# Second attention written out batch by batch, with value tiles of 32 columns and three sets of query and key tiles

## The chip, the cores and the metric

The kernel runs on one core of one Trainium2 chip. The metric is the device time of one execution in microseconds (us). One more execution was recorded by the hardware profiler; all times of single instructions are from that one.

## What is computed

Two layers run over 8 batches of 128 rows by 256 columns. Each layer is a cross attention against a context, and then a mixture of experts; the second layer's attention is what the change is about:

```python
qh = (q @ Wq.T).reshape(N, S_, HEADS, HEAD_DIM).transpose(0, 2, 1, 3)      # 32 heads of 8
kh = (k @ Wk.T).reshape(N, S_, GROUPS, HEAD_DIM).transpose(0, 2, 1, 3)     # 8 groups
vh = (v @ Wv.T).reshape(N, S_, GROUPS, HEAD_DIM).transpose(0, 2, 1, 3)
kh = jnp.repeat(kh, GROUP_HEADS, axis=1)                                   # 4 heads a group
vh = jnp.repeat(vh, GROUP_HEADS, axis=1)
score = jnp.einsum('bhqd,bhkd->bhqk', qh, kh) / math.sqrt(HEAD_DIM)
attn = jax.nn.softmax(score, axis=-1)
out = jnp.einsum('bhqk,bhkd->bhqd', attn, vh)
out = out.transpose(0, 2, 1, 3).reshape(N, S_, EMBED)
return out @ Wfc.T + bfc
...
x = x + _L1_xattn_ref(_layernorm(x, axis=-1), ctx_2048, ctx_2048, ...)
x = x + _L1_ffn_ref(_layernorm(x, axis=-1), ...)
```

## The kernel before

Each engine has a program of its own, written out by hand, and semaphores tie them together. An engine takes its instructions strictly in that order, so the order in the code is the order of the work. The stages follow each other: first attention, routing, first experts, second attention (in the trace from about 243 to 413 us), second experts.

The second attention handles one batch in a step. POOL gathers the rows that the first experts made (`GATHERS`: batches 0 and 1, then 2 and 3, then 4 to 7) and DVE adds them to `X` (`combine`, L1356). For each batch DVE normalises the rows (`rows`, `lb`), PE turns them (`turn_rows`, L727), ACT copies them (`copy_rows`, `nT`), PE makes the queries (`queries`, L734), and ACT and DVE put them into the tile `qs` as a high part (`query_high`, L1035, four instructions) and a low part (`query_low`, L1373, four instructions). SP copies the high part to other partitions by DMA (`repeat_high`). POOL spreads the keys and values of a batch into `km` and `vb` (`spread`).

The scores are made twice. PE makes them with the query rows as partitions (`score`, L746, eight of 128x512, in banks 0 and 1), DVE takes maxima from them (`maxima`, L1383, eight), splits these in two (`split_maxima`, L1395 and L1397), PE turns them (`turn_maxima`, L752) and DVE writes them as extra rows of `qs` (`shifts`, L1403, two). Then PE makes the scores with the keys as partitions and the maxima already subtracted (`by_key`, L761, eight, banks 2 and 3), ACT takes exponentials (`exponentials`, L1055, eight, two tiles `eb`), and PE multiplies them with the values (`weigh`, L769). For each of the 8 groups `vb` has 128 columns, which put that group's value sums into its 8 of the lower 64 partitions of a bank, and the sums of its exponentials into the same 8 of the upper 64; all eight groups add up in one bank. ACT copies the sums (`sums`, L1042, tile `den`), DVE takes 128x256 reciprocals and multiplies (`normalise`, L1411, L1415, tile `on`), PE projects (`project`: a bias matmul of one row, L774, and two matmuls, L776), and DVE adds to `X` and takes statistics (`residual`, L1422, L1426).

Six of the eight steps run in a loop of two steps with two sets of every tile. In the step of batch b PE works on the last five groups of b, on the scores of b+1, on the queries of b+2 and on the first three groups of b+1; the projection of b is in the same step. After the last batch the rows are normalised once more (`norm_rows` into `L`, L1178) and turned (L605) for the second experts.

These lines of PE's step show how single groups of weights stand among the scores:

```python
for g in range(3, GROUPS):
    if g + 1 < GROUPS:
        by_key(i, s, g + 1)
    weigh(i, s, g)
    if ahead >= 1 and g < 6:
        score(*nxt, 2 * (g - 2))
        score(*nxt, 2 * (g - 2) + 1)
```

## Time and profile before

| | us |
|---|---|
| median of three runs | 710.2 (709.64 to 712.31) |
| the profiled execution, its own time | 710.88 |
| span of that execution, first to last instruction | 709.0 |
| PE busy | 606.2 (86%) |
| DVE busy | 387.4 (55%) |
| ACT busy | 210.5 (30%) |
| POOL busy | 63.5 (9%) |

The profile's span is the time between the first and the last instruction; the execution's own time has 1.9 us more around it. Busy shares are averages over stages with different limits. A matmul's busy time runs to the modelled end of its result, and the next one is already streaming by then, so the spacing of matmuls says what each costs, and not the sum of their busy times. An f32 matmul stands in the trace as two records.

### The profile page before, as it was taken

The numbers are of one execution on the slowest core, as the hardware profiler recorded it, in microseconds if no ns is written. First come the engines' busy times: TensorE is split into PE (matmuls) and PEld (weight loads), VectorE is DVE, ScalarE is ACT, GpSimd is POOL, SyncE is SP. The second block draws the span as 40 slices with busy tenths as digits, with TensorE's granted clock in tenths as the row PEclk, the third lists the DMA queues.
The fourth block names the chain that finished last, engine by engine and source line by source line (L and its number), as shares of the span: only waits on it lengthen the run. The fifth ranks groups of instructions, "written<-read, shape, count | busy, mean of one in ns | idle before, by whom it ended". The sixth has DMA issues, their size and how long they took to land. (4 is left out here: it accounts for less than half of the span.)

```text
span 709.0 us, 8533 instructions
## 1 busy us (share of the span) xinstructions
PE 606.2 (86%) x2728; PEld 472.9 (67%) x2728; DVE 387.4 (55%) x793; ACT 210.5 (30%) x411; POOL 63.5 (9%) x71
## 2 busy tenths in 40 slices
PE   4878539898989436999999687999999999999996
PEld 3766339898989323544444264888888888888885
DVE  4865401111111066677777564777667776767775
ACT  3631302222322123444444532222222222222221
POOL 4000720000000271111111010000000000000000
PEclk9966859999999755999999998999999999999999
DMA  9900641636360110000002004333443334443331
GB/s 286 340 1 1 223 170 59 271 121 268 134 260 19 38 40 24 9 7 7 7 7 74 1 0 104 104 104 107 133 118 109 104 104 108 134 120 104 104 105 59
DMA packets 30355, 72.46 MB, mean 102 GB/s; under 512 B 5176, under 2 KB 19895, under 8 KB 29314
## 3 DMA queue, kind: packets, MB, share of 16 engines
q1 hardware_dynamic: 25666, 67.05, 29.7%
q10 hardware_dynamic: 3136, 2.95, 1.3%
q0 software_dynamic: 1536, 2.26, 1.0%
q8 instruction: 8, 0.13, 0.1%
q14 instruction: 9, 0.07, 0.0%
HBM read 61.07 MB, written 12.06 MB: 103 GB/s over the span
## 5 line engine op out<-in xcount | busy, mean ns | idle before, releaser
L849 PE MATMUL bank<-xts,pws 128*128 128x512 f32 x792 | 190.3, 389 | 3.1 <-DVE sg L1515 3.1
L849 PEld LDWEIGHTS bank<-xts,pws 128*128 128x128 f32 x792 | 148.5, 188 | 34.7 <-DVE sg L1515 3.9
L860 PE MATMUL bank<-its,pws 128*128 128x512 f32 x396 | 100.4, 389 | 0.6 <-DVE its L1524 0.6
L860 PEld LDWEIGHTS bank<-its,pws 128*128 128x128 f32 x396 | 74.2, 188 | 16.4 <-DVE its L1524 1.0
L677 PE MATMUL bank<-xsT,ew 128*128 128x192 f32 x352 | 73.1, 333 | 5.5 <-DVE xsT L1332 5.5
L769 PE MATMUL bank<-eb,vb 128*128 128x512 f32 x128 | 69.1, 624 | 9.6 <-ACT eb L1055 9.3
L688 PE MATMUL bank<-hh,ew 128*128 128x192 f32 x352 | 72.1, 329 | 0.4 <-ACT hh L1006 0.2
L1006 ACT ACTIVATE hh<-bank,ew 128x192 f32<-128x192 f32 x88 | 36.9, 421 | 114.4 <-PE bank L677 114.4
L1475 DVE TENSOR_TENSOR pws<-pw,pws 128x768 fp32r<-128x768 f32 x33 | 31.6, 958 | 65.1 <-ACT pws L1095 65.1
L1095 ACT ACTIVATE pws<-pw 128x768 fp32r<-128x768 f32 x33 | 27.9, 846 | 127.4 <-DMA pw<-in_pairs 127.4
L677 PEld LDWEIGHTS bank<-xsT,ew 128*128 128x128 f32 x352 | 60.0, 193 | 6.6 <-issue 3.5
L1121 ACT ACTIVATE sg<-bank 128x512 f32<-128x512 f32 x66 | 38.9, 591 | 78.1 <-PE bank L849 78.1
L688 PEld LDWEIGHTS bank<-hh,ew 128*128 128x128 f32 x352 | 59.7, 191 | 1.9 <-ACT hh L1006 1.9
L1055 ACT ACTIVATE eb<-bank 128x512 f32<-128x512 f32 x64 | 37.1, 596 | 65.6 <-PE bank L761 64.8
L1515 DVE TENSOR_TENSOR sg<-sg,bank 128x512 f32<-128x512 f32 x66 | 45.0, 681 | 12.4 <-DMA wb<-rwT_d 9.4
L1383 DVE TENSOR_REDUCE mxs<-bank 128x4 f32<-128x512 f32 x64 | 41.1, 685 | 11.0 <-PE bank L746 10.8
L1524 DVE TENSOR_TENSOR its<-sg,its 128x512 fp32r<-128x512 f32 x66 | 45.7, 693 | 2.3
L1517 DVE TENSOR_TENSOR sg<-sg,wb 128x512 f32<-128x512 f32 x66 | 45.7, 692 | 2.3
L1332 DVE COPY xsT<-bank 128x384 f32<-128x384 f32 x8 | 4.5, 558 | 76.7 <-PE bank L670 76.4
L746 PE MATMUL bank<-km,qs 96*128 96x512 f32 x64 | 33.9, 599 | 7.3 <-DVE qs L1373 4.5
L769 PEld LDWEIGHTS bank<-eb,vb 128*128 128x128 f32 x128 | 23.2, 196 | 24.1 <-ACT eb L1055 11.5
L761 PE MATMUL bank<-qs,km 128*128 128x512 f32 x64 | 33.2, 539 | 1.9 <-DVE qs L1403 1.9
(213 smaller groups left out, 572.8 us busy)
## 6 DMA issues: line engine op xcount, KB each, us to landing
ew<-in_experts SPq DMA_DIRECT2D x8, 2822.5 KB, 9.4
wb<-rwT_d SPq DMA_DIRECT2D x66, 256.0 KB, 4.3
pw<-in_pairs SPq DMA_DIRECT2D x33, 384.0 KB, 3.4
slot_x<-yg SPq DMA_DIRECT2D x1, 3456.0 KB, 12.5
slot_y<-yg SPq DMA_DIRECT2D x1, 3456.0 KB, 23.1
xs<-slot_x SPq DMA_DIRECT2D x8, 128.0 KB, 9.0
slot_y<-ys ACTq DMA_DIRECT2D x8, 128.0 KB, 3.7
qs<-qs SPq DMA_DIRECT2D x8, 128.0 KB, 2.2
```

Of the source, the lines that this page charges most:

```text
L677: mm = pe.matmul(bank[4 + q % 2][:, 0:SLOTS], ew[:, w, at:at + P], xsT[w][:, k, :], start=(k == 0), stop=(k == KC - 1))
L688: mm = pe.matmul(bank[2 * w + k][:, 0:SLOTS], ew[:, w, at:at + P], hh[w][:, c * SLOTS:(c + 1) * SLOTS], start=(c == 0), stop=(c == HC - 1))
L769: pe.matmul(bank[4 + s][:, :], vb[s][:, g * VW:(g + 1) * VW], eb[k][:].rearrange("p j q -> p (j q)"), start=(g == 0), stop=(g == GROUPS - ...
L849: mm = pe.matmul(bank[4 + 2 * n + h][:, :], pws[a][:, w, at:at + P], xts[x][:, k, h * HALF:(h + 1) * HALF], start=(k == 0 and (a, x) == PA ...
L860: mm = pe.matmul(bank[2 * n + h][:, :], pws[a][:, w, at:at + P], its[x][h][:], start=False, stop=stop and (a, x) == PASSES[-1], skip_group ...
L1006: act.activation(hh[w][:, c * SLOTS:(c + 1) * SLOTS], bank[4 + q % 2][:, 0:SLOTS], ACT.Gelu, bias=ew[:, w, BI_AT + c:BI_AT + c + 1]).then_ ...
L1055: act.activation(eb[k][:].rearrange("p j q -> p (j q)"), bank[2 + k][:, :], ACT.Exp, scale=B_SCALE)\
L1121: act.activation(sg[h][:], bank[4 + h][:, :], ACT.Silu).then_inc(m_sl[h], 1)
L1383: dve.tensor_reduce(mxs[:, u // GH, u % GH, :], bank[u % 2][:, :].rearrange("p (r k) -> p r k", r=GPC), AX_X, ALU.max).then_inc(b_mx[u % 2 ...
L1515: dve.tensor_tensor(sg[h][:], sg[h][:], bank[6 + h][:, :], ALU.mult).then_inc(m_mu[h], 1)
L1517: dve.tensor_tensor(sg[h][:], sg[h][:], wb[w][:, h * HALF:(h + 1) * HALF], ALU.mult)\
L1524: dve.tensor_tensor(its[1][h][:], sg[h][:], its[0][h][:].bitcast(F32), ALU.subtract)\
```

## The change

The loops of the second attention are written out on all engines, so that each batch has its own instructions. Three sets of `qs`, `km` and `vb` (`SETS`) take the place of two, and there are eight tiles `eb`.

Values: a group now has a tile of 32 columns in `vb` (8 values, one column of ones, the rest zero). `weigh(b, a)` is a round of four matmuls that write to partitions 0 to 31, 32 to 63, 64 to 95 and 96 to 127 of bank 4; two rounds make a batch. The compiled program gives each of the four a tile of 128 rows by 32 columns of PE, at columns 0, 32, 64 and 96. All eight are f32, as before. The order of the groups is `TURNS`, and the values of two groups share 32 partitions by adding zeros to the other's columns.

After the last round: ACT copies the whole bank (`copy_sums`, 128x512), PE turns it in four pieces (`turn_sums`), DVE takes reciprocals of 128x32 and multiplies 128x256 (`normalise`), PE turns the result back in two pieces (`turn_heads`), ACT copies it (`copy_heads`), then `project` as before. This tail of batch t-1 is done in the step of batch t. Queries are made two batches ahead, in bank 7 beside the turned maxima. The first combine takes batch 0 alone, the statistics are taken in smaller lots, and the rows of the first six batches are normalised for the second experts before the last projection.

```diff
-VW = 2 * GROUPS * HD
+VT = 32
+ROUNDS = GROUPS // 4
+SETS = 3
+TURNS = tuple(2 * c + a for a in range(ROUNDS) for c in range(4))
+VR = 4 * VT
...
-        GATHERS = ((0, 1), (2, 3), (4, 5, 6, 7))
+        GATHERS = ((0,), (1,), (2, 3), (4, 5, 6, 7))
...
-        vb = [sb(f"vb{s}", [P, GROUPS * (VW + HD) + VW // 2]) for s in range(2)]
+        vb = [sb(f"vb{s}", [P, ROUNDS * (VR + 2 * HD)]) for s in range(SETS)]
...
+            qs = [scoped(scope, f"qs{s}", [P, GC, GH, P], F32R) for s in range(SETS)]
...
+            eb = [scoped(scope, f"eb{g}", [P, GH, P]) for g in range(GROUPS)]
+            os_ = [scoped(scope, f"os{s}", [P, GH, P]) for s in range(2)]
+            rc = [scoped(scope, f"rc{s}", [P, HEADS]) for s in range(2)]
+            onq = [scoped(scope, f"onq{s}", [P, HEADS, HD]) for s in range(2)]
...
+                if n > 0:
+                    spread(n - 1)
+            for b in range(SETS, B):
+                spread(b)
...
+            def queries(b):
+                pe.wait_ge(b_ts, b + 1)
+                if b > 0:
+                    pe.wait_ge(b_ql, GH * b)
+                if b > 1:
+                    pe.wait_ge(b_sm, GC * (b - 1))
...
+            def weigh(b, a):
+                if a == 0 and b > 0:
+                    pe.wait_ge(b_o, b)
+                pe.wait_ge(b_e, GROUPS * b + 4 * a + 4)
+                for c in range(4):
+                    g = 4 * a + c
+                    mm = pe.matmul(bank[4][c * VT:(c + 1) * VT, :], vb[b % SETS][:, g * VT:(g + 1) * VT],
+                                   eb[g][:].rearrange("p j q -> p (j q)"), start=(a == 0), stop=(a == ROUNDS - 1))
+                mm.then_inc(b_pv, 1)
+
+            def turn_sums(b):
+                pe.wait_ge(b_o, b + 1)
+                if b > 0:
+                    pe.wait_ge(b_oc, b)
+                for j in range(GH):
+                    at = (2 * (j % 2) + j // 2) * P
+                    mm = pe.transpose(bank[5][:, at:at + P], os_[b % 2][:, j, :], ident)
+                mm.then_inc(b_t1, 1)
+
+            def turn_heads(b):
+                pe.wait_ge(b_n, 2 * b + 2)
+                for m in range(2):
+                    mm = pe.transpose(bank[5][:, m * P:(m + 1) * P],
+                                      onq[b % 2][:, m * HEADS // 2:(m + 1) * HEADS // 2, :].rearrange("p h d -> p (h d)"),
+                                      ident)
+                mm.then_inc(b_t2, 1)
...
+            def project(b):
+                pe.wait_ge(b_oc, b + 1)
+                pe.wait_ge(b_ts, min(b + 4, B))
+                if b > 0:
+                    pe.wait_ge(b_x, b)
...
+            def attention_step(t):
+                if t > 0:
+                    turn_sums(t - 1)
+                for u in (2, 3):
+                    by_key(t, u)
+                    if t + 1 < B:
+                        score(t + 1, u)
+                if t + 2 < B:
+                    turn_rows(t + 2)
+                by_key(t, 4)
+                if t + 1 < B:
+                    score(t + 1, 4)
+                if t > 0:
+                    turn_heads(t - 1)
+                if t + 2 < B:
+                    queries(t + 2)
+                by_key(t, 5)
+                if t + 1 < B:
+                    score(t + 1, 5)
+                weigh(t, 0)
+                by_key(t, 6)
+                if t + 1 < B:
+                    score(t + 1, 6)
+                if t > 0:
+                    project(t - 1)
+                by_key(t, 7)
+                if t + 1 < B:
+                    score(t + 1, 7)
+                weigh(t, 1)
+                if t + 1 < B:
+                    turn_maxima(t + 1)
+                if t + 2 < B:
+                    score(t + 2, 0)
+                    score(t + 2, 1)
+                if t + 1 < B:
+                    by_key(t + 1, 0)
+                    by_key(t + 1, 1)
...
+                score(0, u)
+                if u == 1:
+                    queries(1)
+            turn_maxima(0)
+            score(1, 0)
+            score(1, 1)
+            by_key(0, 0)
+            by_key(0, 1)
+            for t in range(B):
+                attention_step(t)
+            turn_sums(B - 1)
+            turn_heads(B - 1)
+            project(B - 1)
...
+            def copy_sums(b):
+                act.wait_ge(b_pv, ROUNDS * (b + 1))
...
+                act.activation(os_[b % 2][:].rearrange("p j q -> p (j q)"), bank[4][:, :], ACT.Copy).then_inc(b_o, 1)
+
+            def copy_heads(b):
+                act.wait_ge(b_t2, b + 1)
...
+                act.activation(on[b % 2][:].rearrange("p m q -> p (m q)"), bank[5][:, 0:D], ACT.Copy).then_inc(b_oc, 1)
+
+            def attention_step(t):
+                for u in range(4):
+                    exponentials(t, u)
+                if t + 2 < B:
+                    copy_rows(t + 2)
+                exponentials(t, 4)
+                if t > 0:
+                    copy_heads(t - 1)
+                if t + 2 < B:
+                    query_high(t + 2)
+                for u in range(5, GROUPS):
+                    exponentials(t, u)
+                if t == 0:
+                    deviation(4, B)
+                if t == B - 1:
+                    act.activation(warm[:, 6:7], cst[:, 0:1], ACT.Sqrt)
+                copy_sums(t)
+
+            copy_rows(0)
+            query_high(0)
+            deviation(1, 2)
+            copy_rows(1)
+            query_high(1)
+            deviation(2, 4)
+            for t in range(B):
+                attention_step(t)
+            deviation(0, B - 2)
+            copy_heads(B - 1)
...
+            def normalise(b):
+                dve.wait_ge(b_t1, b + 1)
+                if b > 1:
+                    dve.wait_ge(b_t2, b - 1)
+                turned = bank[5][:, :].rearrange("p (h n) -> p h n", n=2 * HD)
+                dve.reciprocal(rc[b % 2][:], turned[:, :, HD]).then_inc(b_n, 1)
+                dve.wait_ge(b_n, 2 * b + 1)
+                dve.tensor_tensor(onq[b % 2][:], turned[:, :, 0:HD], over(rc[b % 2][:].unsqueeze(2), [P, HEADS, HD]),
+                                  ALU.mult).then_inc(b_n, 1)
+
...
+            def attention_step(t):
+                if t + 1 < B:
+                    maxima(t + 1, (0, 1))
+                if t == 0:
+                    combine(3)
+                    several(dve.bn_stats(stat[:, b, :], X[:, b, :]) for b in range(4, B))
+                    norm_vars(4, B)
+                else:
+                    normalise(t - 1)
+                if t + 1 < B:
+                    maxima(t + 1, (2, 3, 4))
+                if t + 2 < B:
+                    query_low(t + 2)
+                if t + 1 < B:
+                    maxima(t + 1, (5, 6))
+                if t == B - 1:
+                    dve.wait_ge(n_bn, 2 * B - 2)
+                    norm_vars(0, B - 2)
+                if t > 0:
+                    residual(t - 1)
+                if t == 0:
+                    rows(3)
+                if t == 1:
+                    norm_roots(4, B)
+                if 0 < t < B - 3:
+                    rows(t + 3)
+                if t + 1 < B:
+                    maxima(t + 1, (7,))
+                    split_maxima(t + 1)
+                    shifts(t + 1)
...
+            norm_stats(X, 0, 1)
+            rows(0)
...
+            norm_stats(X, 1, 2)
+            rows(1)
+            query_low(0)
+            maxima(0, (0, 1, 2, 3))
+            query_low(1)
+            maxima(0, (4, 5, 6, 7))
+            split_maxima(0)
             combine(2)
...
+            norm_stats(X, 2, 4)
+            shifts(0)
+            rows(2)
+            for t in range(B):
+                attention_step(t)
+            norm_roots(0, B - 2)
+            for b in range(B - 2):
                 norm_rows(L[:, b, :], X, b).then_inc(m_ln, 1)
-            attention_step(B // 2 - 1, 1, 0)
+            normalise(B - 1)
+            residual(B - 1)
...
+            norm_vars(B - 2, B)
+            norm_roots(B - 2, B)
+            for b in range(B - 2, B):
+                norm_rows(L[:, b, :], X, b).then_inc(m_ln, 1)
```

PE, in the middle of a batch's step, before (b_e: an exponential is done, b_mx: a maximum is taken; ISA and REGISTER_ALU rows are the loop's own):

```order
L761 MATMUL bank<-qs,km 128x512 [waits b_e0]
L769 MATMUL bank<-eb,vb 128x512 [waits b_e1]
L745 ISA
L746 MATMUL bank<-km,qs 128x512 [waits b_mx0]
L746 MATMUL bank<-km,qs 128x512 [waits b_mx1]
L761 MATMUL bank<-qs,km 128x512 [waits b_e1]
L768 REGISTER_ALU
L769 MATMUL bank<-eb,vb 128x512 [waits b_e0]
```

And now, from the fifth `by_key` of a batch on (b_o: the sums of the batch before are copied, b_oc: its heads are copied):

```order
L772 MATMUL bank<-qs,km 128x512 [waits b_e]
L755 MATMUL bank<-km,qs 128x512 [waits b_mx]
L781 MATMUL bank<-eb,vb 32x512 [waits b_e,b_o]
L781 MATMUL bank<-eb,vb 32x512 x3
L772 MATMUL bank<-qs,km 128x512 [waits b_e]
L755 MATMUL bank<-km,qs 128x512 [waits b_mx]
L807 MATMUL bank<-bfr,cst 128x256 [waits b_ts,b_oc]
L809 MATMUL bank<-wfT,on 128x256 x2
L772 MATMUL bank<-qs,km 128x512 [waits b_e]
L755 MATMUL bank<-km,qs 128x512 [waits b_mx]
L781 MATMUL bank<-eb,vb 32x512 [waits b_e]
L781 MATMUL bank<-eb,vb 32x512 x3
```

The eight weights of a batch now stand in two rounds of four, each behind the exponentials of its round, and the projection of the batch before stands between the rounds.

DVE, from the shifts (L1403) of a batch to its projection's addition, before (b_d: sums are copied, b_fc: the projection is done, b_qh: high parts are written):

```order
L1403 TENSOR_TENSOR qs<-bank,cst 32x512 [waits b_mt]
L1403 TENSOR_TENSOR qs<-bank,cst 32x512
L1411 RECIPROCAL den<-den 128x256 [waits b_fc0,b_d0]
L1412 ISA
L1415 TENSOR_TENSOR on<-bank,den 64x256 [waits b_n0]
L1415 TENSOR_TENSOR on<-bank,den 64x256
L1371 ISA
L1373 TENSOR_TENSOR qs<-bank,qs 32x2x128 [waits b_qh0]
L1373 TENSOR_TENSOR qs<-bank,qs 32x2x128 x3
L1422 ISA [waits b_fc0]
L1422 TENSOR_TENSOR X<-X,bank 128x256
```

And now, from the shifts of a batch (L1427) to the same addition for the batch before it:

```order
L1427 TENSOR_TENSOR qs<-bank,cst 32x512 [waits b_mt]
L1427 TENSOR_TENSOR qs<-bank,cst 32x512
L1411 TENSOR_REDUCE mxs<-bank 128x4 [waits b_s,b_ms]
L1411 TENSOR_REDUCE mxs<-bank 128x4 [waits b_s]
L1437 RECIPROCAL rc<-bank 128x32 [waits b_t1]
L1439 TENSOR_TENSOR onq<-bank,rc 128x256 [waits b_n]
L1411 TENSOR_REDUCE mxs<-bank 128x4 [waits b_s] x3
L1402 TENSOR_TENSOR qs<-bank,qs 32x2x128 [waits b_qh]
L1402 TENSOR_TENSOR qs<-bank,qs 32x2x128 x3
L1411 TENSOR_REDUCE mxs<-bank 128x4 [waits b_s] x2
L1444 TENSOR_TENSOR X<-X,bank 128x256 [waits b_fc]
```

The reciprocals are of 32 columns and not 256, they wait for PE's turned sums (b_t1), and five maxima stand between them and the low parts of the queries.

DVE, at the start of the stage, before, from the split of the first batch's maxima to the combine after it:

```order
L1395 TENSOR_SCALAR mhl<-mxs 128x2x16 [waits b_mx1,b_mx0]
L1397 SCALAR_TENSOR_TENSOR mhl<-mxs,mhl 128x2x16 [waits b_ms]
L1403 TENSOR_TENSOR qs<-bank,cst 32x512 [waits b_mt]
L1403 TENSOR_TENSOR qs<-bank,cst 32x512
L1356 SCALAR_TENSOR_TENSOR X<-yg,wt,X 128x256 [waits f_gt2]
L1356 SCALAR_TENSOR_TENSOR X<-yg,wt,X 128x256 x3
L1356 SCALAR_TENSOR_TENSOR X<-yg,wt,X 128x256 [waits f_x]
L1356 SCALAR_TENSOR_TENSOR X<-yg,wt,X 128x256 x3
```

And now, with the combine of batches 2 and 3 and their statistics ahead of the first shifts (L1427):

```order
L1385 SCALAR_TENSOR_TENSOR X<-yg,wt,X 128x256 [waits f_gt2]
L1385 SCALAR_TENSOR_TENSOR X<-yg,wt,X 128x256
L1385 SCALAR_TENSOR_TENSOR X<-yg,wt,X 128x256 [waits f_x]
L1385 SCALAR_TENSOR_TENSOR X<-yg,wt,X 128x256
L1191 BN_STATS stat<-X 128x6 [waits f_x]
L1191 BN_STATS stat<-X 128x6
L1198 BN_AGGR mv<-stat 128x2 [waits dv]
L1198 BN_AGGR mv<-stat 128x2
L1204 RECIPROCAL rstd<-std 128x2 [waits n_std,n_var]
L1427 TENSOR_TENSOR qs<-bank,cst 32x512 [waits b_mt,dv]
L1427 TENSOR_TENSOR qs<-bank,cst 32x512
L1395 TENSOR_SCALAR lb<-X,mv,rstd 128x256 [waits b_t]
```

What stood behind the first shifts now stands ahead of them in part, and the combine of batches 4 to 7 still follows.

## Rows read from the trace of the kernel before

**Rows 1.** The page's first line.
```profile
span 709.0 us, 8533 instructions
```
**Rows 2.** Groups, 280 to 380 us: busy us, mean ns; idle time ahead.
```profile
L1383 DVE TENSOR_REDUCE mxs<-bank 128x4 f32<-128x512 f32 x48 | 30.8, 685 | 8.3 <-PE bank L746 8.1
L1055 ACT ACTIVATE eb<-bank 128x512 f32<-128x512 f32 x50 | 29.1, 596 | 42.6 <-PE bank L761 41.7
...
L1373 DVE TENSOR_TENSOR qs<-bank,qs 32x256 fp32r<-32x256 f32 x26 | 11.0, 422 | 1.7 <-ACT qs L1035 0.7
L1411 DVE RECIPROCAL den<-den 128x256 f32<-128x256 f32 x6 | 10.5, 1753 | 2.5 <-ACT den L1042 2.5
L1035 ACT ACTIVATE qs<-bank 32x256 fp32r<-32x256 f32 x24 | 8.9, 372 | 0.4
```
**Rows 3.** Timeline, one step of the loop: start us, us, engine, instructions, idle time before.
```profile
325.22 1.05 PE L734 MATMUL bank<-nT,wqT 128*128 128x128 f32 x8
...
326.03 0.71 PE L761 MATMUL bank<-qs,km 128*128 128x512 f32 x2
...
330.81 0.29 PEld L774 LDWEIGHTS bank<-bfr,cst 1*128 1x128 f32 x2 [0.76 <-issue]
...
332.19 0.41 PEld L746 LDWEIGHTS bank<-km,qs 96*128 96x128 f32 x2
```
**Rows 4.** Chain of waits, batch 7: start us, us, what.
```profile
392.83 0.23 PE bank L761
393.06 0.86 PE bank L769 x2
```
**Rows 5.** Timeline, from the last batch's first exponentials to the end of the stage.
```profile
388.15 0.18 DVE L1395 TENSOR_SCALAR mhl<-mxs 128x32 fp32r<-128x32 f32 x1
...
388.62 0.44 PE L752 MATMUL bank<-cst,mhl 128*128 128x128 f32 x2 [0.47 <-DVE mhl L1397]
...
389.09 1.31 DVE L1403 TENSOR_TENSOR qs<-bank,cst 32x512 fp32r<-32x512 f32 x2 [0.53 <-PE bank L752]
...
390.45 0.73 PE L761 MATMUL bank<-qs,km 128*128 128x512 f32 x2 [0.54 <-DVE qs L1403]
...
390.99 1.08 ACT L1055 ACTIVATE eb<-bank 128x512 f32<-128x512 f32 x2 [0.25 <-PE bank L761]
...
400.59 2.35 DVE L1178 TENSOR_SCALAR L<-X,mv,rstd 128x256 f32<-128x256 f32 x7
...
407.76 0.76 PE L774 MATMUL bank<-bfr,cst 1*128 1x256 f32 x2 [3.56 <-DVE on L1415]
...
410.32 2.88 PE L605 MATMUL bank<-cst,L 128*128 128x128 f32 x16
...
410.56 0.42 DVE L1422 TENSOR_TENSOR X<-X,bank 128x256 f32<-128x256 f32 x1 [2.85 <-PE bank L776]
...
412.29 0.41 DVE L1178 TENSOR_SCALAR L<-X,mv,rstd 128x256 f32<-128x256 f32 x1
```
**Rows 6.** Timeline of the stage's start.
```profile
246.98 1.01 POOL L513 DMA_INDIRECT yg<-slot_y,sli  x1 [0.30 <-issue]
...
249.40 2.50 DVE L1356 SCALAR_TENSOR_TENSOR X<-yg,wt,X 128x256 f32<-128x256 f32 x4 [10.10 <-DMA yg<-slot_y,sli]
...
262.35 1.19 PE L746 MATMUL bank<-km,qs 96*128 96x512 f32 x2 [4.49 <-DVE qs L1373]
...
271.81 3.38 DVE L1356 SCALAR_TENSOR_TENSOR X<-yg,wt,X 128x256 f32<-128x256 f32 x8
271.84 1.22 PE L761 MATMUL bank<-qs,km 128*128 128x512 f32 x2 [1.40 <-DVE qs L1403]
```
**Rows 7.** Windows, PE alone: stretch, its length, busy us (records), granted clock, DMA.
```profile
28.00:32.00 4.00, 2.84 (x17) 1.00 1.05 350
...
276.00:278.00 2.00, 2.00 (x8) 0.50 0.00 0
278.00:280.00 2.00, 1.23 (x3) 0.86 0.00 0
```

423 lines of the change are left out of this document (134 added, 289 removed).

## The prediction

> **What bounds the kernel now.** The page gives a span of 709.0 us [rows 1]; the execution around it took 710.88, 0.7 above the median of 710.2, and I add every gain to 710.88. The second attention is a repeated step, and two starts of the first `by_key` of a batch, 326.03 and four batches later 390.45, give its length: 64.42 / 4 = 16.1 us [rows 3, 5]. So the first `by_key` of batch 1 falls at 326.0 - 2 x 16.1 = 293.8 and that of batch 7 at 390.45. I split the stage there into a start, six steps, and an end.
>
> What is last in a step? The groups show DVE's largest work, 48 maxima in six steps, eight a step, of 685 ns each, waiting only 8.3 us in all, while ACT's exponentials wait 42.6 us for `by_key` [rows 2]. PE is in nearly every link. The chain shows what its matmuls cost in a stream: `by_key` 0.23, `weigh` 0.86 in two records, 0.43 each [rows 4]. Eight weights are 6.9 of the 16.1 us, the largest item of any engine in this stage. Before a step can end, PE turns the maxima (388.62), DVE writes the shifts (389.09, two in 1.31) and only then comes the next `by_key` (390.45) [rows 5]: 1.8 us in which PE has little else. The step is PE's stream plus that link.
>
> **The change, part by part.** PE holds 32 columns for each weight instead of 128, but eight weights of two records and 512 streamed columns stay, and I expect none of them to be shorter for that by itself. Whether the change saves anything on PE hangs on four tiles running side by side, which no row shows. From below: all four together, a round costs two records, 2 x 0.43 = 0.86. From above: one behind the other, 8 x 0.43 = 3.44. I take the value between: PE keeps its order, as every engine here, and the two records of one tile must follow each other, since they use the same columns; the second tile's first record can start with the first tile's second, and so on like a staircase. That is 5 x 0.43 = 2.15. I choose it because the two records of a weight stand behind each other in the trace [rows 4], and the order has the four matmuls one behind another.
>
> A round also changes the shape of PE's tiles and back. The nearest row is the bias matmul of one row: its weights wait 0.76 us for nothing that the trace names, and the whole projection takes 332.19 - 330.81 = 1.38 us, against six records of 256 columns at 0.215, that is 1.29 [rows 3]. So a change costs between 0 and 0.76; I take 0.2, nearer to the second row, which holds a change's whole effect on the stream, and 0.4 a round. A round costs 2.55.
>
> The Trainium skill, "TensorEngine Tiling (Array Packing)", Tiling Modes, says that changing the tiling mode drains TensorE, which speaks against this change, as its rounds change the mode four times a batch. The 0.76 us above could be such a drain; with 0.76 for each of the four changes, a step would be up to 2.2 us longer than below.
>
> New on PE are six transposes. Sixteen took 2.88 us, 0.18 each [rows 5], so 0.7 for `turn_sums` and 0.4 for `turn_heads`. ACT gets a 512-column copy (0.6, as an exponential) and a 256-column one (0.4, as one of L1035) for two smaller ones; it has waits enough to cover them. DVE's reciprocal of 1.75 us [rows 2] shrinks to 32 columns; I take 0.4 for it and 0.45 for the multiply (L1422, 0.42 [rows 5]). The step's DVE work falls by nearly 2 us, which counts only if DVE is last.
>
> Now one step, with 0 at the first `by_key`. An exponential starts 0.54 after its `by_key` (390.45, 390.99 [rows 5]) and lasts 0.6. PE: two `by_key`, `turn_sums` until 1.2, `by_key` 2 (exponential 0 done at 1.15), `by_key` 3 at 1.7, rows turned, `by_key` 4 at 2.5. `score` 4 needs the third maximum: DVE does two (1.3), `normalise` (0.85, after a short wait), a third: 3.0. Then `turn_heads` to 3.6 and the queries, 0.8 (326.03 - 325.22 [rows 3]), to 4.4; `by_key` and `score` 5 to 4.9; the first round to 7.45; `by_key` and `score` 6 to 7.9; the projection, 1.4, to 9.3; `by_key` 7; its exponential is done 0.54 + 0.6 later, at 10.45; the second round to 13.0; the maxima turned and DVE started after 0.47 (389.09 - 388.62 [rows 5]), 13.5; shifts 1.31, 14.8; next `by_key`: **14.9**.
>
> Is DVE later? Its fifth maximum is done at 4.2; `query_low` waits for ACT (queries ready 4.6, four times 0.37), starts at 6.2 and takes four times 0.42 plus latency, to 8.0; maxima to 9.3, the projection's end at 9.5, residual 0.9 (twice L1422's 0.42 and a gap), rows 0.4 (412.29 [rows 5]), a maximum 0.7, the split 0.47 (388.15 to 388.62): 11.9. That is ahead of 13.0, so PE is last. The step gains 1.2 us. There are five like it, and one (batch 6) without queries, for which the same walk gives 14.0: 5 x 1.2 + 2.1 = 8.1.
>
> The start. DVE's first combine begins at 249.40, behind four gathers of 1.31 each (1.01 and 0.30), and takes 2.50 for two batches [rows 6]. Now two gathers and one batch will do: 2.6 + 1.25, and less statistics, so `score` comes at about 257.7 for 262.35. But ahead of the first shifts DVE then has batch 1's low queries (1.7), a combine of 2.5 and its statistics (1.8), and PE a set of queries between `score` 1 and 2: the first `by_key` is at 273.5, not 271.84 [rows 6]. In the step of batch 0 the combine of four batches, 3.38 [rows 6], and statistics stand ahead of the third maximum; `score` 4 waits for that until 281.0, and the queries behind it, at half clock (the clock in this part is 0.50 [rows 7]), take 2.0, ACT 1.6, `query_low` 1.8. I come to 294.0 for batch 1's first `by_key`: 0.2 lost.
>
> The end, from batch 7's first `by_key`. Before: to the last row of L, 412.29 + 0.41 - 390.45 = 22.25. Now the rounds end at 10.9, `copy_sums` 11.7, the standard deviations of six batches come behind it on ACT, and DVE's six rows (2.35 for seven [rows 5], so 2.0) behind those, until 14.2; `normalise` waits for them: 15.05; heads turned and copied 15.95; the projection at half clock, as now (407.76 to 410.56, 2.8 [rows 5]), 18.75; from there 2.1 as now and 0.5 for a second batch: 21.3. Gain 0.9. What these hide is the old tail's reciprocal; in the new one DVE's rows are in its place.
>
> POOL's third set lets `spread` start a batch earlier; SP's DMA of high queries is issued at about 6.3 in the step and needed at 13.5. I cost both at nothing; with one set less, `spread` would still have a step's time. The written-out loops drop register instructions, which the trace counts as no work; nothing too.
>
> Sum: -8.1 + 0.2 - 0.9 = -8.8, so 710.88 - 8.8 = 702.1, or 701.4 seen from the median. **Forecast 702 us**, with 697 to 706 from a switch of 0 or 0.45 and half a microsecond a step for waits that I may have missed.
>
> **Rivals.** First, the four tiles run fully side by side, a round of 0.86 and 0.4. PE is then at 11 us when the split ends at 11.7, DVE sets the step: 11.7 + 0.5 + 1.3 = 13.5. Batch 6 gives 11.5, the start gains 2.0, the end 3.3: 5 x 2.6 + 4.6 + 2.0 + 3.3 = 22.9, so **688**. For it: nothing binds the tiles but PE's order. Against: the two records in one tile.
>
> The Trainium skill, "TensorE: Matmul & The Clock Gate", Part 3, gives 2.38 times for three column tiles. By my estimate from that page four would give 3.2 times, a round of 1.1 and the switch, and the sum would be this rival's 688. No row here shows it.
>
> Second, the other side: the tiles don't overlap. A round is 3.44 + 0.4 = 3.85; the first ends at 8.75, `by_key` 7 is at 10.6, the second round runs from 11.75 to 15.6, and the step is 17.4: 1.3 longer. Batch 6 0.5, the start 3.2 and the end 1.6 on top: 5 x 1.3 + 5.3 = 11.8, so **723**. For it: PE shows no overlap of two matmuls anywhere here, and the new transposes and shape changes come on top. It decides from a round of about 3.1 us on, between the staircase and this.
>
> Third, the change does its part, but the step stays: two rounds hold PE where eight single weights filled the gaps, and the chain queries, ACT, `query_low` in one step may be later than I think by 1 us: **710**. A falling clock is a milder form: PE would have gaps, but from 28 to 32 us, with 2.84 of 4 us busy, the clock stayed at 1.00, and after saturation it rose within 278 to 280 [rows 7].
>
> **How the numbers follow.** Staircase 0.45, side by side 0.20, no overlap 0.25, no gain 0.10. About 0.5%, 3.5 us, is what a measurement can tell. Faster: 0.20 and nearly all of the staircase, 0.62; same: 0.12; slower: 0.26. The range runs from 687, which holds most of the side-by-side case, to 717, which leaves out most of the no-overlap case (0.18).
>
> **What would show it.** Starts of the new `weigh` records within a round 0.43 apart and a round of 2.2 us: the staircase; four starts together: the first rival; 3.4: the second. Step length 14.9, last wait that of `turn_maxima` behind the second round. First `by_key` of batch 0 near 273.5. If DVE waits long for `query_high` and PE for maxima, my walk is wrong even where the rounds are right.

## The result, and the profile after

The changed kernel takes 692.8 us in the median of four executions (686.53 to 701.65), against 710.95 for the kernel before on the same chip. One of the four, the profiled one at 701.65, was in the slower of the chip's two states, so the ratio of 0.972 (0.968 to 0.976) is of the other three (median 691.0), and a second profile of the same kernel is read beside the first (688.77 us, the first experiment below). The direction was forecast, the size was not: 702 was forecast, a gain of 8.8 us, and 18 came in the median of all four, 20 in that of the three.

Where the time went is read from a few starts. First the profiled execution, from its timeline: POOL's first gather, `by_key` (now L772) first of batch 0, of batch 1 and of batch 7, and the last rows of L. Columns are start us, us, engine, instruction, idle time before and what ended it.

```profile
244.32 1.05 POOL L520 DMA_INDIRECT yg<-slot_y,sli  x1 [147.53 <-POOLq L494]
...
277.86 0.80 PE L772 MATMUL bank<-qs,km 128*128 128x512 f32 x1 [5.55 <-DVE qs L1427]
...
296.71 0.50 PE L772 MATMUL bank<-qs,km 128*128 128x512 f32 x1 [0.92 <-DVE qs L1427]
...
384.04 0.50 PE L772 MATMUL bank<-qs,km 128*128 128x512 f32 x1 [1.40 <-DVE qs L1427]
...
403.48 0.74 DVE L1207 TENSOR_SCALAR L<-X,mv,rstd 128x256 f32<-128x256 f32 x2
```

The same five places in the second profile:

```profile
240.69 1.05 POOL L520 DMA_INDIRECT yg<-slot_y,sli  x1 [148.19 <-POOLq L494]
...
269.55 0.79 PE L772 MATMUL bank<-qs,km 128*128 128x512 f32 x1 [3.23 <-DVE qs L1427]
...
288.51 0.79 PE L772 MATMUL bank<-qs,km 128*128 128x512 f32 x1 [0.93 <-DVE qs L1427]
...
371.04 0.50 PE L772 MATMUL bank<-qs,km 128*128 128x512 f32 x1 [1.40 <-DVE qs L1427]
...
390.00 0.74 DVE L1207 TENSOR_SCALAR L<-X,mv,rstd 128x256 f32<-128x256 f32 x2
```

For the kernel before the same places are 242.99, 271.84, 293.74, 390.45 and 412.29 + 0.41 ([rows 5, 6] and the same view). The differences:

| stretch, us | before | forecast change | profiled run | second profile |
|---|---|---|---|---|
| ahead of the first gather | 242.99 | 0 | 244.32 | 240.69 |
| first gather to batch 1's first `by_key` | 50.75 | +0.2 | 52.39 | 47.82 |
| six steps, to batch 7's first `by_key` | 96.71 | -8.1 | 87.33 | 82.53 |
| end, to the last rows of L | 22.25 | -0.9 | 20.18 | 19.70 |
| rest of the span | 296.30 | 0 | 295.58 | 296.16 |
| span | 709.0 | -8.8 | 699.8 | 686.9 |

The first line is not touched by the change and still varied between 237.4 and 244.3 us over the profiles of this study. That is noise of 3 us or so in every total, which is why I compare the lengths of the stage as well: 169.7 us before, 159.9 and 150.1 after. For the later experiments "the stage" is always from the first gather to the last rows of L, and "six steps" as in the table.

The page's first line, and the groups from 300 to 384 us (busy us, mean ns, idle before) that answer to [rows 1, 2]:

```profile
span 699.8 us, 8448 instructions
```

```profile
L1411 DVE TENSOR_REDUCE mxs<-bank 128x4 f32<-128x512 f32 x46 | 30.7, 688 | 4.6 <-PE bank L755 4.1
...
L1402 DVE TENSOR_TENSOR qs<-bank,qs 32x256 fp32r<-32x256 f32 x20 | 8.4, 421 | 11.9 <-ACT qs L1072 11.5
...
L1420 DVE TENSOR_SCALAR mhl<-mxs 128x32 fp32r<-128x32 f32 x6 | 2.4, 404 | 0.2
```

The maxima wait less for PE than before, 4.6 us for 8.3, and `query_low` now waits 11.9 us, nearly all of it for ACT's high queries, where it waited 1.7: the queries have become the link that DVE waits on. The split, 0.18 us before [rows 5], has a mean of 0.40. In the second profile (290 to 372 us) the two are 11.3 and 0.41.

Now the round itself. Timeline of PE in one step of the profiled execution, weight loads (PEld) among it:

```profile
302.60 1.07 PE L781 MATMUL bank<-eb,vb 128*32 128x512 f32 x8
...
302.60 0.16 PEld L781 LDWEIGHTS bank<-eb,vb 128*32 128x32 f32 x8 [0.36 <-issue]
303.59 0.19 PEld L772 LDWEIGHTS bank<-qs,km 128*128 128x128 f32 x1 [0.84 <-issue]
```

and the eight records of that round as one line (durations min, median, max in ns; first and last start):

```profile
L781 PE MATMUL bank<-eb,vb x8: 592/605/617, 302.6 to 303.1; 128*32 128x512 f32 x8
```

Four weights of two records take 0.99 us until the next instruction. A weight alone took 0.86 before [rows 4]. All first records start at about 302.6 and all second ones at about 303.1: the four tiles run side by side, and by my estimate from these two numbers the two shape changes together cost 0.99 - 0.86 = 0.13 us. Every round of the second profile that runs at clock 1.00 is as long. In the windows of the second profile the clock (the column behind POOL's) and the busy time of PE show the other thing that is new. Columns: stretch, its length, busy us (records) of PE, PEld, DVE, ACT, POOL, granted clock, DMA share, GB/s.

```profile
302.00:306.00 4.00, 2.39 (x11) 1.82 (x12) 3.15 (x7) 0.94 (x2) 1.69 (x3) 0.88 0.00 0
306.00:310.00 4.00, 4.00 (x20) 3.32 (x20) 2.86 (x5) 2.59 (x6) 0.00 (x0) 0.69 0.00 0
310.00:314.00 4.00, 4.00 (x20) 1.66 (x18) 2.22 (x5) 2.59 (x6) 0.00 (x0) 1.00 0.15 33
314.00:318.00 4.00, 2.28 (x14) 0.83 (x13) 3.37 (x9) 1.20 (x2) 1.94 (x2) 1.00 0.00 0
318.00:322.00 4.00, 3.08 (x11) 2.33 (x10) 3.09 (x6) 1.37 (x3) 0.43 (x2) 0.59 0.00 0
```

The stretch from 314 to 318, where PE is idle most, is followed by one at 0.59: the clock has dropped to its lower level, 1.2 GHz, for most of it. In the kernel before, seven such windows from 304 to 332 us all show 1.00. The timeline of PE in between shows the idle time:

```profile
314.74 1.06 PE L781 MATMUL bank<-eb,vb 128*32 128x512 f32 x8
317.34 0.44 PE L763 MATMUL bank<-cst,mhl 128*128 128x128 f32 x2 [1.54 <-DVE mhl L1422]
317.56 0.70 PE L755 MATMUL bank<-km,qs 96*128 96x512 f32 x2
319.18 1.22 PE L772 MATMUL bank<-qs,km 128*128 128x512 f32 x2 [0.92 <-DVE qs L1427]
```

The second round is done, and PE waits 1.54 us for DVE's split maxima and 0.92 for its shifts. The `by_key` pair behind that lasts 1.22 us; at full clock it lasts 0.73 [rows 5]. So DVE sets the step now, not PE, and PE's waiting seems to cost a second time through the clock, which the experiments test. Steps of the second profile are 16.0, 14.7, 14.5, 13.5, 12.8 and 11.1 us long (the last is batch 6).

### The profile page after: what moved, and what is told of

Read it like the earlier page. It is cut to its first block, busy times and chain, and to the rows that moved or that the text cites. A ratio compares the mean times of both kernels' runs of the same rounds, so it can differ in the third digit from the quotient of the medians.

```text
span 699.8 us, 8448 instructions
## 1 busy us (share of the span) xinstructions
PE 587.2 (84%) x2776; PEld 469.0 (67%) x2776; DVE 379.8 (54%) x787; ACT 209.4 (30%) x411; POOL 63.7 (9%) x74
## 4 chain that ended last, share of the span: by engine, by line
PE 71%; DVE 14%; issue 4%; DMA 4%; ACT 3%; POOL 2%; ACTq 0%; SPq 0%; POOLq 0%; DVEq 0%
PE bank L886 25%; PE bank L897 12%; PE bank L682 8%; PE bank L693 8%; PE bank L772 3%; DVE mxs L1411 2%; DVE qs L1402 2%; POOL slot_x L487 2%; PE bank L744 2%; PE bank L755 2%; DMA X<-in_x 1%; ACT qs L1072 1%; DVE X L1385 1%; DVE qs L1427 1%; PE bank L621 1%
## 5 line engine op out<-in xcount | busy, mean ns | idle before, releaser
L1547 DVE TENSOR_TENSOR sg<-sg,bank 128x512 f32<-128x512 f32 x66 | 45.0, 681 | 11.7 <-DMA wb<-rwT_d 8.6
L772 PE MATMUL bank<-qs,km 128*128 128x512 f32 x64 | 37.4, 608 | 12.8 <-DVE qs L1427 12.5
L755 PE MATMUL bank<-km,qs 96*128 96x512 f32 x64 | 32.2, 534 | 7.8 <-DVE mxs L1411 6.6
L772 PEld LDWEIGHTS bank<-qs,km 128*128 128x128 f32 x64 | 15.4, 252 | 27.2 <-DVE qs L1427 16.0
L1366 DVE TENSOR_SCALAR yT<-bank,ew 128x192 f32<-128x192 f32 x16 | 5.9, 413 | 48.0 <-PE bank L693 48.0
## 6 DMA issues: line engine op xcount, KB each, us to landing
slot_y<-yg SPq DMA_DIRECT2D x1, 3456.0 KB, 22.8
```

The costliest lines, as they stand in the source:

```text
L755: pe.matmul(bank[u % 2][:, :], qs[b % SETS][0:QK, u // GH, u % GH, :], km[b % SETS][0:QK, u // GH].rearrange("p r k -> p (r k)"), start=Tr ...
L772: pe.matmul(bank[2 + u % 2][:, :], km[b % SETS][:, g // GPC, g % GPC, :], qs[b % SETS][:, g // GPC].rearrange("p j q -> p (j q)"), start=T ...
L1547: dve.tensor_tensor(sg[h][:], sg[h][:], bank[6 + h][:, :], ALU.mult).then_inc(m_mu[h], 1)
```

## Experiments

My theory for what follows: the rounds run side by side, the step is then DVE's chain (ACT's high queries, `query_low`, three maxima, split, shifts), 13.5 us at clock 1.00, and the clock takes part of that back. Rivals: the gain comes from the order, the three sets and the short reciprocal rather than from the tiles; the clock is a symptom that costs nothing.

**The changed kernel again.** No edit.

> The changed kernel once more, for a second profile. First theory (a round of four weights runs side by side in 1.0 us; PE then idles ahead of the maxima and of the next by_key, and the granted clock falls to 0.50 in some steps): median 687 to 695 us, a round again 1.0 to 1.1 us, and the steps uneven, those with the clock at 1.00 near 13 us and those that meet 0.50 near 15 to 16. Rival (the step is set by the queries, ACT, query_low chain and the clock is beside the point): steps even within 0.5 us, whatever the clock.

Measured: 694.4 us median of five (688.77 to 694.81), ratio to the kernel before 0.977 (0.973 to 0.981); the profile is the second one above. The steps of batches 1 to 5 go from 16.0 down to 12.8; that of batch 4 (333.69 to 347.20), whose windows show 1.00, takes 13.51. At the clock's lower level `by_key` pairs and their neighbours are longer, as shown; that this costs the time, and does not only go along with it, needs the next runs.

**Only the tiles undone.** Every weight is 128 columns wide again, with its values in the columns of its group and zeros beside them; all eight add into the whole bank. The lines that lay out `vb` to match are left out here.

```diff
...
-mm = pe.matmul(bank[4][c * VT:(c + 1) * VT, :], vb[b % SETS][:, g * VT:(g + 1) * VT],
-               eb[g][:].rearrange("p j q -> p (j q)"), start=(a == 0), stop=(a == ROUNDS - 1))
+at = g * VP - c * VT - a * 2 * HD
+mm = pe.matmul(bank[4][:, :], vb[b % SETS][:, at:at + VR],
+               eb[g][:].rearrange("p j q -> p (j q)"), start=(g == 0), stop=(g == GROUPS - 1))
```

> Only the column tiles are undone: every weight is 128 columns wide again and the eight of a batch add into the whole bank one behind another; order, sets of buffers, short reciprocal and tail stay as changed. First theory (the gain comes from the four tiles running side by side): a round costs 8 x 0.43 = 3.4 us, PE is last in the step again, the step about 17 us, and the time 710 to 724 us, so no gain over the kernel before, or a loss. Rival (the gain comes from the new order, three sets and the short reciprocal): a round costs 3.4 us but the time stays within 5 us of the changed kernel, 690 to 698 us.

Measured: 712.0 us, ratio 1.002 (0.999 to 1.006). The whole gain is gone: six steps take 98.8 us (96.7 before), 16.6 each, the stage 173.2 (169.7 before). Timeline of PE, one step:

```profile
342.06 3.60 PE L781 MATMUL bank<-eb,vb 128*128 128x512 f32 x8
345.09 0.79 PE L771 MATMUL bank<-qs,km 128*128 128x512 f32 x1
...
348.71 3.70 PE L781 MATMUL bank<-eb,vb 128*128 128x512 f32 x8 [0.46 <-ACT eb L1079]
352.25 0.38 PE L762 MATMUL bank<-cst,mhl 128*128 128x128 f32 x2
```

A round takes 3.0 to 3.5 us from its first start to that of the next instruction, and the turned maxima follow without a wait: PE is last. So the new order, the third set and the short reciprocal bring nothing by themselves, as long as PE is last; with the tiles the gain comes.

**PE's gaps filled.** Unused matmuls stand in the two gaps.

```diff
+def fill(n):
+    for _ in range(n):
+        pe.matmul(bank[5][:, :], keys[0:QK, 0, 0:P], keys[0:QK, 0, 0:BANK], start=True, stop=True)
 ...
 weigh(t, 1)
 if t + 1 < B:
+    fill(5)
     turn_maxima(t + 1)
 ...
 if t + 1 < B:
+    fill(4)
     by_key(t + 1, 0)
```

> Nothing is left out; unused matmuls are added on PE where it idles: five of 512 columns (about 0.22 us each, 1.1 us) between the second round and the turned maxima, four (0.9 us) ahead of the next by_key. First theory (the falling clock costs part of the gain): the granted clock stays at 1.00 through the steps, each is 13.0 to 13.6 us, the time 680 to 687 us, and the runs agree within 2 us. Rival (the clock falls in idle time and costs nothing, DVE sets the step): the time is the same as the changed kernel's, or up to 6 us longer, a microsecond a step, where the added matmuls come in the way.

Measured: 686.5 us (685.08 to 688.34), ratio 0.966 (0.962 to 0.969). The first four of the six steps are 13.51, 13.49, 13.50 and 13.50 us; the six take 79.3 us where the second profile had 82.5 and the profiled execution 87.3. More work made the kernel 8 us faster than the changed one on the same chip (694.4). The rival that the clock is a symptom falls.

**Only the first gap filled.** The same with `fill(5)` alone.

> As the filled kernel, but with the five unused matmuls between the second round and the turned maxima alone; the gap ahead of the next by_key stays empty. If the first gap (1.6 us in the filled kernel's trace, from 342.44 to 344.04) is what lets the clock fall: steps of 13.5 us and 685 to 688 us, as with both filled. If the second (from the second score to by_key, 0.9 us) does it: steps between 13 and 16 us and 690 to 695 us, as the changed kernel's. If each does part: between, 687 to 690 us.

Measured: 685.0 us (683.09 to 686.43), ratio 0.966 (0.962 to 0.970), steps again 13.50, 13.49, 13.51, 13.49, and windows from 304 to 332 us all at 1.00, of which four:

```profile
304.00:308.00 4.00, 4.00 (x26) 2.10 (x25) 1.91 (x5) 3.32 (x8) 0.00 (x0) 1.00 0.00 1
308.00:312.00 4.00, 3.82 (x19) 1.95 (x19) 3.87 (x9) 1.19 (x2) 0.83 (x1) 1.00 0.14 32
312.00:316.00 4.00, 2.88 (x14) 1.57 (x12) 3.37 (x8) 1.08 (x2) 1.53 (x3) 1.00 0.00 0
316.00:320.00 4.00, 4.00 (x28) 2.47 (x26) 2.30 (x4) 3.33 (x9) 0.00 (x0) 1.00 0.02 4
```

With the first gap filled the clock stays at 1.00, though the second (0.92 us) is still there. The second alone wasn't tried.

**Every weight twice, in two orders.** Sums and divisor both double. In the first kernel the round is issued as tiles 0 to 3 and again 0 to 3, in the second tile by tile.

```diff
-for c in range(4):
+for c, n in [(c, n) for n in range(2) for c in range(4)]:      # first kernel
+for c, n in [(c, n) for c in range(4) for n in range(2)]:      # second kernel
```

> Every round of four weights is issued twice, tiles 0 to 3 and then 0 to 3 again; sums and their divisor both double, so the output stays. If the four tiles run side by side: a round of 16 records takes 2.0 us, PE's second round ends 2 us later in a step, 1.6 of which its gap ahead of the maxima holds, so the step is 13.9 us with a clock that stays at 1.00, and the time 685 to 692 us, no more than that of the changed kernel with half the records. If a doubled round takes over 2.5 us, the tiles overlap only in part, and the step is over 15 us.

> The same sixteen records a round, but issued tile by tile: both weights of tile 0, both of tile 1, and so on. If a matmul that must wait for its own tile holds up those behind it in PE's order (the reason given for the staircase in the prediction), a round is 4 to 5 times 0.86, 3.4 to 4.3 us, and the step some 16 us. If each tile takes its own work from the stream as it comes, the round takes 2.0 us as with the other order, and the time is the same as with the other order within 3 us.

Measured: 689.0 us (two executions, 687.98 and 689.96) and 688.3 (687.74 and 688.84). PE's timeline, first kernel:

```profile
332.46 1.92 PE L781 MATMUL bank<-eb,vb 128*32 128x512 f32 x16
334.32 0.50 PE L772 MATMUL bank<-qs,km 128*128 128x512 f32 x1
```

second kernel:

```profile
332.93 1.94 PE L781 MATMUL bank<-eb,vb 128*32 128x512 f32 x16
334.80 0.50 PE L772 MATMUL bank<-qs,km 128*128 128x512 f32 x1
```

Sixteen records take 1.86 and 1.87 us, and the steps are 13.60 and 13.65: these two orders cost the same, and a matmul that must wait for its own tile does not hold up those of other tiles. Twice the weighing costs only 0.1 us a step against the filled kernels, but that is in part an offset. The round now ends 0.9 us later, POOL's spread, which that end releases, no longer meets DVE's split, and the split is 0.18 us again. Against the 13.1 us without that meeting (last experiment) the doubling costs 0.5, and PE, which turns the maxima without a wait, is last. The clock of the first kernel is 1.00 in every window from 290 to 370 us, here with the doubled weights in place of unused matmuls, and all its steps of batches 1 to 5 are 13.59 or 13.60.

**DVE's rows late.** Residual, statistics and next rows move behind the shifts.

```diff
-if t > 0:
-    residual(t - 1)
-...rows(3), norm_roots(4, B), rows(t + 3)
 if t + 1 < B:
     maxima(t + 1, (7,))
     split_maxima(t + 1)
     shifts(t + 1)
+if t > 0:
+    residual(t - 1)
+...rows(3), norm_roots(4, B), rows(t + 3)
```

> On DVE the residual, its statistics and the next rows (0.41 + 0.43 + 0.40 = 1.24 us) move from ahead of the eighth maximum to behind the shifts; nothing else. First theory (with side-by-side rounds DVE's chain ACT queries, query_low, three maxima, split, shifts is last in a step, as the first rival of the prediction had it): the split ends 1.24 us earlier, the step at clock 1.00 is 12.3 us, PE's first gap shrinks from 1.6 to about 0.4 us, and the time is 678 to 684 us. Rival (PE's stream is last): the maxima still wait for PE, the step at clock 1.00 stays 13.5 us, and the time 686 to 694 us.

Measured: 682.3 us (681.9 to 684.7), ratio 0.963 (0.960 to 0.967), the clock 1.00 in every window from 290 to 362 us. But the step is 13.1 us, not 12.3. DVE's timeline tells why: `query_low` begins 7.0 us after `by_key` (313.65), 1.0 later than in the kernel with both gaps filled (338.35 - 332.38), still waiting for ACT's high queries.

```profile
320.65 1.78 DVE L1402 TENSOR_TENSOR qs<-bank,qs 32x256 fp32r<-32x256 f32 x4 [2.03 <-ACT qs L1072]
...
324.47 0.18 DVE L1420 TENSOR_SCALAR mhl<-mxs 128x32 fp32r<-128x32 f32 x1
```

The work that was moved now delays the next maxima, score 4 waits for one of them, and the queries stand behind score 4 on PE. So the split starts 10.8 us after `by_key`, just where the kernel with both gaps filled has it (343.19 - 332.38):

```profile
343.19 0.58 DVE L1426 TENSOR_SCALAR mhl<-mxs 128x32 fp32r<-128x32 f32 x1
```

In these steps nothing of the 1.24 came. The 0.4 us that the step is shorter are the split's: 0.18 us for 0.58, as it no longer meets POOL's spread (last experiment).

**The queries moved up too.**

```diff
+turn_rows(t + 2)        # now behind by_key 2, was behind score 3
 by_key(t, 4)
+queries(t + 2)          # was behind the turned heads
 score(t + 1, 4)
 turn_heads(t - 1)
-queries(t + 2)
```

and ACT copies the rows behind exponential 2 and the high queries ahead of the heads.

> The rows late as in the run before last but two (DVE: residual, statistics and rows behind the shifts), and now the queries of the next but one batch moved up: PE turns their rows behind by_key 2 and makes the queries ahead of score 4 and the turned heads, ACT copies the rows behind exponential 2 and the high queries ahead of the heads. First theory (the chain queries, ACT's high queries, query_low, maxima, split, shifts is last, and the 1.24 us moved before came back only as 0.4 a step because score 4, and the queries behind it in PE's order, waited for the maxima that DVE then did later): query_low starts 1.0 to 1.2 us earlier in the step, the step is 11.9 to 12.3 us, and the time 674 to 678 us. Rival (PE's stream or ACT's exponentials are the bound by now): the step stays at 12.9 to 13.3 us and the time at 680 to 684 us.

Measured: 677.2 us (673.13 to 680.41), ratio 0.954 (0.948 to 0.960): the version that beats both kernels, the changed one by 14 to 17 us in the medians. `query_low` begins 5.7 us after `by_key` (319.38):

```profile
325.08 1.78 DVE L1403 TENSOR_TENSOR qs<-bank,qs 32x256 fp32r<-32x256 f32 x4 [0.68 <-ACT qs L1072]
```

Steps are 11.7 to 12.3 us, the six 72.1, the stage 136.1 against 169.7 before. Here PE turns the maxima without a wait, right behind the second round: PE is last again. The queries moved up without the late rows weren't tried.

**The projection into the gap.** With the rows late, PE's projection moves behind the scores that follow the turned maxima.

```diff
-if t > 0:
+if t == B - 1:
     project(t - 1)
 by_key(t, 7)
 ...
     score(t + 2, 1)
+if 0 < t < B - 1:
+    project(t - 1)
 if t + 1 < B:
     by_key(t + 1, 0)
```

> The rows late, as before, and PE's projection (1.4 us) moved from ahead of by_key 7 into the gap between the scores of the next but one batch and the next by_key, where it is useful work in place of the unused matmuls. First theory, if the second gap is what counts for the clock: steps of 12.3 us and 677 to 681 us. If the first gap counts: PE's second round ends up to 1.4 us earlier, the first gap grows again, the clock falls, 682 to 690 us. Rival: the projection does not fit between the scores and the shifts' end (1.3 us), by_key comes up to 0.5 us later, step 12.8 us and 681 to 684 us.

Measured: 688.3 us (686.52 to 694.86), 6 us worse than with the rows late alone. PE's timeline:

```profile
294.09 0.49 PE L755 MATMUL bank<-km,qs 96*128 96x512 f32 x1 [1.42 <-DVE mxs L1413]
294.51 1.06 PE L781 MATMUL bank<-eb,vb 128*32 128x512 f32 x8
295.81 0.69 PE L763 MATMUL bank<-cst,mhl 128*128 128x128 f32 x2 [0.23 <-DVE mhl L1424]
296.15 1.20 PE L755 MATMUL bank<-km,qs 96*128 96x512 f32 x2
297.28 1.22 PE L807 MATMUL bank<-bfr,cst 1*128 1x256 f32 x2
298.43 2.08 PE L809 MATMUL bank<-wfT,on 128*128 128x256 f32 x4
299.94 0.99 PE L772 MATMUL bank<-qs,km 128*128 128x512 f32 x1
```

I had looked for the gap in the wrong place. The second round doesn't end earlier: score 7 waits for DVE, and the idle time stands there (1.42), ahead of the round. Right behind it the clock is at 0.50 (window 298 to 302), and the projection, at 2.7 us from its start to `by_key`, is on the path.

**The start changed.** First POOL's spread of batches 0 to 2 ahead of all gathers, on the changed kernel; then that, the two edits before, and batch 0's shifts ahead of the combine.

```diff
+for b in range(SETS):
+    spread(b)
 pairs_used = pool.value_load(...)
 ...
-    if n > 0:
-        spread(n - 1)
```

> POOL spreads keys and values of the batches 0 to 2 before it waits for the first experts, ahead of all gathers, instead of between them. First theory (DVE's instructions in the start of the second attention last longer while POOL runs its spread: about 3.7 us over five of them): the combines take 2.5 us again, the row normalisations 0.41, the first by_key of batch 0 comes 3 to 4 us earlier after the first gather, and the time falls by 2.5 to 4 us, to 689 us. Rival (those instructions waited for the gathers' data and not for POOL): they stay as long, and the time moves by less than 1 us. Third: the spread meets DVE in the experts instead and the loss only moves there: the stage ahead is 2 to 4 us longer, the time the same.

> The rows late and the projection late, as before, and two more in the start: POOL spreads the batches 0 to 2 ahead of the gathers, and DVE writes batch 0's shifts ahead of the combine of batches 2 and 3 (2.5 us and 1.7 us of statistics). First theory: the first by_key of batch 0 comes 3 to 4 us earlier, batch 0's step takes back up to 2 us of it as the combine then stands there, and the runs scatter less since POOL's spread no longer meets DVE's combines; 674 to 680 us. Rival (the start is bound by DVE's sum of work, wherever the shifts stand): the first by_key of batch 1 stays within 0.5 us, and the time equals that of the kernel with rows and projection late.

Measured: 690.4 us (682.77 to 695.36) with the spread alone, ratio 0.966 (0.958 to 0.974), an interval that overlaps the changed kernel's; first gather to first `by_key` is 29.07 us, and 28.86 in the second profile without the edit. Nothing is gained in this start. POOL and DVE do meet once in the second profile, where two rows of batch 1's combine take 1.67 us for the 1.01 they take here, but DVE then waits for ACT's standard deviation, 2.85 us there and 3.56 here, and that wait takes it in. In the profiled execution of the changed kernel they meet more often; POOL and DVE there:

```profile
249.47 2.15 POOL L508 TENSOR_TENSOR km<-keys,cst 96x512 fp32r<-96x512 f32 x2
...
250.61 1.16 DVE L1395 TENSOR_SCALAR lb<-X,mv,rstd 128x256 f32<-128x256 f32 x1
```

A row of 0.41 us lasts 1.16 and ends with POOL's spread. That profile's first `by_key` comes 33.54 us after the gather; in the other profiles with this start it is 28.8 to 29.1. That the meeting makes the difference isn't shown, as it stood in one profile only. The second kernel, 691.0 us, had its first `by_key` 2.6 us earlier (26.25), but batch 0's step took 21.3 for 17.85: the combine then stands there. The rival comes nearer than the theory: batch 1's first `by_key`, 47.55 us after the gather, is 0.8 later than in the kernel with rows and projection late (46.79), which is over the 0.5 that the rival allowed, and the total, with a ratio of 0.974 for both, is not told apart from that kernel's.

**POOL's spread later.** On the kernel with the first gap filled.

```diff
 pool.wait_ge(b_pv, ROUNDS * (b - SETS + 1))
+pool.wait_ge(b_mt, b - SETS + 2)
```

> The kernel with the first gap filled, and one wait more on POOL: its spread for the batch three ahead, which the end of the second round released at the moment in which DVE splits the maxima, now waits for the turned maxima too. First theory (DVE's split lasts 0.57 us instead of 0.18 because POOL's spread is running): the split takes 0.18 us again, the five steps with a spread are 13.1 us each for 13.5, the six steps 77.3 us for 79.3, and the time 682 to 684 us. Rival (the split is longer for another reason, the order of the new kernel or its tiles): 0.57 us and 13.5 us as before, 684 to 687 us.

Groups of the kernel without the edit, from 295 to 375 us, DVE's first half of the split (busy us, mean ns, idle before):

```profile
L1425 DVE TENSOR_SCALAR mhl<-mxs 128x32 fp32r<-128x32 f32 x6 | 2.5, 410 | 0.2
```

and with it:

```profile
L1426 DVE TENSOR_SCALAR mhl<-mxs 128x32 fp32r<-128x32 f32 x6 | 1.1, 182 | 0.2
```

Measured: the split is back at 182 ns, as before the change (0.18 [rows 5]), and each step is shorter by what its split had been too long. The steps of batches 2 to 4 take 13.09 to 13.11 us instead of 13.5, that of batch 1, whose split had lasted 0.37, 13.33 instead of 13.50; batch 5's, without a spread, had been 13.11 already. The six take 77.9 for 79.3, 1.4 us less where 2.0 was expected, the stage 145.1 for 147.3. The total, 685.2 us (683.21 to 690.27), is not told apart from 685.0.

## Why the prediction was right or wrong

**The failed step is the round.** The prediction gave a round 2.15 us and 0.4 for its changes of shape, since "the two records of one tile must follow each other" and PE keeps its order, "like a staircase". The records of one tile do follow each other, 0.5 us apart; but they hold up no other tile. A round is 0.99 us. That is the first rival, at 0.20 less likely than the staircase at 0.45, and its step of 13.5 us, with DVE last and the split ending at 11.7, stands in the filled kernels (13.50; the split ends 11.6 us after `by_key`). That it fits to a hundredth is luck: 0.4 of the 13.5 are the split's meeting with POOL's spread, which the rival did not have, and without it the step is 13.1. The rival's total of 22.9 us is also what the stage lost there, 169.7 - 146.9 = 22.8, in part by luck again: its start was 0.8 too small and its end 0.7 too large.

**PE last in the step: wrong with it.** The walk had PE at 13.0 us and DVE at 11.9. DVE's split ended at 11.6 in the filled kernel, 0.4 of it POOL's; PE's two rounds were 3 us too long.

**The clock: wrong.** The prediction set a falling clock aside as "a milder form", as a stretch of 28 to 32 us with gaps had kept 1.00 [rows 7]. That row is from another stage and says nothing of these gaps. Against the filled kernel it costs 82.5 - 79.3 = 3.2 us over six steps in the second profile and 86.2 - 79.3 = 6.9 in that of the early spread, whose six steps have the same work. The changed kernel's medians are 691 to 694 us, those of the filled ones 685 to 687.

**A change of shape.** I took 0.2 each; both together cost 0.13 by the estimate above. The Trainium skill, "TensorEngine Tiling (Array Packing)", Tiling Modes, says that changing the mode drains TensorE, which the prediction weighed with 0.76 us for each change. The trace doesn't show such a price: 0.13 us for both changes of a round, so 0.26 for the four changes of a step, where the prediction had up to 2.2 us more by that rule.

**What four tiles bring.** Measured, 8 x 0.43 = 3.44 us [rows 4] against 0.99, a factor of 3.5. The Trainium skill, "TensorE: Matmul & The Clock Gate", Part 3, has 2.38 times for three column tiles; the estimate of 3.2 for four made from it was nearer than my staircase (3.44 / 2.55 = 1.35).

**The start: sign wrong.** I had 0.2 lost, and the second profile has 2.9 gained. Batch 0's first `by_key` came 28.86 us after the first gather, as before (28.85), where I had 30.5; its step took 19.0 for my 20.5. **The end** gained 2.1 to 2.6, not 0.9; its order (DVE's six rows ahead of `normalise`, the projection at half clock) was as told, and the term too small.

**POOL's spread at nothing: wrong.** It starts as the second round ends, and the short rounds put that end where DVE splits the maxima, which costs 0.4 us in three steps and 0.2 in one. The third set is not the cause: with it and full-width weights the split is 0.18 us in every step, as the spread comes after it (319.34, the split at 316.44).

**Second rival, no overlap.** It does not describe the changed kernel, but its step was tried by undoing the tiles: 16.6 us and 712 us, where it had 17.4 and 723. Its decision point fits: with a round of 3.0 to 3.5 us nothing is gained.

**Third rival, the chain of the queries.** That chain is last, as it said, but not later than in the walk; it bounds the gain at 13.5 us a step and doesn't cancel it.

Still open: why the start of the first profile was 4.7 us longer, and what makes the stages ahead vary by 7 us.

## What to carry to other kernels

If several matmuls use few columns each, put them on separate column tiles and issue them in a row; the two orders tried here cost the same. When PE becomes faster than the engine beside it, look at the granted clock right behind its new waits, and move the other engine's work out of the link that PE waits for before giving PE still less to do. A move off the critical link gains only as much as the next wait in program order lets through: here nothing of 1.24 us in the repeated steps, until the queries moved too. And ask what an earlier end releases: here POOL's spread, right onto the split that PE waits for. When a step gets shorter by 0.4 us, look for the instruction that got shorter before crediting the edit.

## What the hardware showed that I had not expected

- Four fp32 weights of 32 columns and 512 streamed columns took 0.99 us together, eight took 1.86 or 1.87: the second four cost 0.87, as much as one alone [rows 4].
- Behind PE's waits of 1.54 and 0.92 us the granted clock was at its lower level, 1.2 GHz, in some steps and not in others; with unused matmuls in the first wait it stayed at 2.4 GHz in all six steps, and the kernel was some 8 us faster on the same chip (686.5 for 694.4).
- A small DVE instruction on SBUF (0.18 us) took 0.57 while POOL's `tensor_tensor` ran, and one of 0.41 took 1.16; the maxima, which read PSUM, kept their 0.69. The Trainium skill, "SBUF — State Buffer", 🔬 SBUF: two separate sides, says that GpSimd and DVE's instructions in a 2-port mode or with two SBUF inputs share a port pair, and that whichever starts first holds it for its whole instruction. The trace agrees, if these rows are of that kind: the 1.16 us end at 251.77, 0.15 after POOL's spread (249.47 + 2.15).
